# Roundings, copies and results of a fused cross-attention and feed-forward kernel, put in another order at its end

### What is the reference?

```python
x = x + cross_attention(layernorm(x), ctx)      # 32 heads, 8 key/value groups, head size 128
x = x + ffn(layernorm(x))

def act_quant(x):                               # per row, to 8-bit integers
    scale = 127.0 / clip(max(abs(x), -1), EPS)
    return clip(round(x * scale), -128.0, 127.0) / scale

def weight_quant(w):                            # to -1, 0, 1 times one scale
    scale = clip(mean(abs(w)), EPS)
    return clip(round(w / scale), -1.0, 1.0) * scale

def bitlinear(x, w):
    return act_quant(x) @ weight_quant(w).T

def ffn(x):                                     # 512 -> 1376 -> 512
    return bitlinear(silu(bitlinear(x, w_gate)) * bitlinear(x, w_up), w_down)
```

### Which lines change?

`round_x` and `int_x` of tile 1 are put earlier among the last attention units, and so is the clearing of the padding of `hq`. In the feed-forward steps of tiles 3 to 6, `int_x` is put ahead of `result`; in that of tile 2, ahead of `h_max_of`. In the step of tile 7, tile 6's `round_h` and `int_h` are put ahead of tile 7's own work. The last tile's maximum is taken in three parts rather than two; the right part of its rounding, and the copy of the right part of its transpose, are done by VectorE, and `result` of tile 5 stands behind that rounding, `result` of tile 6 behind that copy. TensorE's order is as before.

```diff
--- before.py
+++ after.py
@@ -84,7 +84,7 @@
 
 H_DEQS = (slice(10, 11), slice(13, 14))
 X_MAX, X_SCALE, X_INV, X_DEQ, X_DEQ_G, X_DEQ_U = slice(0, 1), slice(1, 2), slice(3, 4), slice(4, 6), slice(4, 5), slice(5, 6)
-H_MAX, H_SCALE, H_INV, H_MAX_A, H_MAX_B = (slice(i, i + 1) for i in (6, 7, 9, 11, 12))
+H_MAX, H_SCALE, H_INV = (slice(i, i + 1) for i in (6, 7, 9))
 
 
 def abs_in_unit(n):
@@ -178,6 +178,7 @@
         fsum, wsc, winv = fstat[:, 0:3], fstat[:, 4:7], fstat[:, 8:11]
         xn = sb("xn", [P, 2, HID], F32)
         fq = sb("fq", [P, 2, 16], F32)
+        h_max_parts = sb("h_max_parts", [P, 3], F32)
         magic_col = sb("magic_col", [P, 1], F32)
 
 
@@ -312,6 +313,7 @@
         d_mm, res_done = sems("d_mm res_done")
         xqt_in, hqt_in = sems("xqt_in0 xqt_in1"), sems("hqt_in0 hqt_in1")
         pad_done, h_pool_done = sems("pad_done h_pool_done")
+        h_last_rounded, hqt_last = sems("h_last_rounded hqt_last")
 
         def need(eng, s, count):
 
@@ -774,30 +776,28 @@
 
             def last_round_h():
                 act.wait_ge(h_inv_done, TILES)
-                for chunks in LAST_PARTS:
-                    cols = slice(chunks[0] * P, min((chunks[-1] + 1) * P, FF))
-                    act.activation(hid[:, 1, cols], hid[:, 1, cols], ACT.Identity, scale=fq[:, 1, H_INV],
-                                   bias=magic_col[:, :]).then_inc(h_rounded, 1)
+                cols = slice(0, LAST_PARTS[1][0] * P)
+                act.activation(hid[:, 1, cols], hid[:, 1, cols], ACT.Identity, scale=fq[:, 1, H_INV],
+                               bias=magic_col[:, :]).then_inc(h_rounded, 1)
 
             def last_copy_hqt():
                 last = hqt[:, 1, :, :].rearrange("p c r -> p (c r)")
                 b = LAST_PARTS[1]
                 act.wait_ge(hqt_mm, 1)
                 act.activation(last[:, 0:b[0] * P], b_pt[:, 0:b[0] * P // 2].bitcast(BF16), ACT.Copy).then_inc(hqt_done, 1)
-                act.wait_ge(hqt_mm, 2)
-                full = len(b) - 1
-                act.activation(last[:, b[0] * P:b[-1] * P], b_ot[:, 0:full * P // 2].bitcast(BF16), ACT.Copy)
-                act.activation(last[0:FFL, b[-1] * P:FFC * P], b_ot[0:FFL, full * P // 2:(full + 1) * P // 2].bitcast(BF16),
-                               ACT.Copy).then_inc(hqt_done, 1)
 
             def ff_step(t, i):
+                if t == TILES - 1:
+                    round_h(t - 1, 1 - i)
                 if t < TILES:
                     silu(t, i, 0)
                 if t + 1 < TILES:
                     round_x(t + 1, 1 - i)
                 if t < TILES:
                     silu(t, i, 1)
+                if t < TILES - 1:
                     round_h(t - 1, 1 - i)
+                if t < TILES:
                     silu(t, i, 2)
                 if t + 2 < TILES:
                     x_norm(t + 2, i)
@@ -866,10 +866,10 @@
             exps(UNITS - 2)
             silu(0, 0, 0)
             silu(0, 0, 1)
+            round_x(1, 1)
             high_ot(UNITS - 3)
             silu(0, 0, 2)
             exps(UNITS - 1)
-            round_x(1, 1)
             high_ot(UNITS - 2)
             silu(0, 0, 3)
             copy_xqt(1, 1)
@@ -1180,13 +1180,13 @@
 
             def last_max(part):
 
-                cols = (slice(0, 2 * GUN), slice(2 * GUN, FF))[part]
-                dve.wait_ge(h_done, 4 * TILES - 2 + 2 * part)
-                dve.tensor_reduce(fq[:, 1, (H_MAX_A, H_MAX_B)[part]], hid[:, 1, cols], AX.X, ALU.max,
+                first, end = ((0, 2), (2, 3), (3, 4))[part]
+                dve.wait_ge(h_done, 4 * TILES - 4 + end)
+                dve.tensor_reduce(h_max_parts[:, part:part + 1], hid[:, 1, first * GUN:end * GUN], AX.X, ALU.max,
                                   apply_absolute_value=True).then_inc(h_part_max, 1)
-                if part == 1:
-                    dve.wait_ge(h_part_max, 2)
-                    dve.tensor_tensor(fq[:, 1, H_MAX], fq[:, 1, H_MAX_A], fq[:, 1, H_MAX_B], ALU.max).then_inc(h_max_done, 1)
+                if part == 2:
+                    dve.wait_ge(h_part_max, 3)
+                    dve.tensor_reduce(fq[:, 1, H_MAX], h_max_parts[:, :], AX.X, ALU.max).then_inc(h_max_done, 1)
 
             def h_scale(t, i):
                 dve.wait_ge(h_max_done, t + 1)
@@ -1200,10 +1200,23 @@
                 dve.tensor_scalar(hq[:, i, 0:FF], hid[:, i, :], MAGIC, None, ALU.subtract).then_inc(h_int_done, 1)
 
             def last_int_h():
-                for part, chunks in enumerate(LAST_PARTS):
-                    cols = slice(chunks[0] * P, min((chunks[-1] + 1) * P, FF))
-                    dve.wait_ge(h_rounded, TILES + part)
-                    dve.tensor_scalar(hq[:, 1, cols], hid[:, 1, cols], MAGIC, None, ALU.subtract).then_inc(h_int_done, 1)
+                at = LAST_PARTS[1][0] * P
+                dve.wait_ge(h_inv_done, TILES)
+                dve.tensor_scalar(hid[:, 1, at:FF], hid[:, 1, at:FF], fq[:, 1, H_INV], MAGIC, ALU.mult, ALU.add).then_inc(h_last_rounded, 1)
+                dve.wait_ge(h_rounded, TILES)
+                dve.wait_ge(hqt_in[1], 16 * (TILES // 2 - 1))
+                dve.tensor_scalar(hq[:, 1, 0:at], hid[:, 1, 0:at], MAGIC, None, ALU.subtract).then_inc(h_int_done, 1)
+                dve.wait_ge(h_last_rounded, 1)
+                dve.tensor_scalar(hq[:, 1, at:FF], hid[:, 1, at:FF], MAGIC, None, ALU.subtract).then_inc(h_int_done, 1)
+
+            def last_copy_hqt():
+                last = hqt[:, 1, :, :].rearrange("p c r -> p (c r)")
+                b = LAST_PARTS[1]
+                full = len(b) - 1
+                dve.wait_ge(hqt_mm, 2)
+                dve.tensor_copy(last[:, b[0] * P:b[-1] * P], b_ot[:, 0:full * P // 2].bitcast(BF16))
+                dve.tensor_copy(last[0:FFL, b[-1] * P:FFC * P],
+                                b_ot[0:FFL, full * P // 2:(full + 1) * P // 2].bitcast(BF16)).then_inc(hqt_last, 1)
 
             def result(t, i):
                 dve.wait_ge(d_mm, t + 1)
@@ -1224,28 +1237,36 @@
                     x_aggr(t + 2, i)
                 if t == 2:
                     gate_up(t, i, 0)
+                    int_x(t + 1, 1 - i)
                 if t < TILES:
                     h_max_of(t - 1, 1 - i)
                 elif t == TILES:
-                    last_max(1)
+                    last_max(2)
                 if t <= TILES:
                     h_scale(t - 1, 1 - i)
+                if t == TILES - 1:
+                    result(t - 3, 1 - i)
+                    int_h(t - 1, 1 - i)
+                if t == TILES:
+                    last_int_h()
                 if 2 < t < TILES:
                     gate_up(t, i, 0)
-                if t >= 3:
+                if 2 < t < TILES - 1:
+                    int_x(t + 1, 1 - i)
+                if t >= 3 and t != TILES - 1:
                     result(t - 3, 1 - i)
-                if t + 1 < TILES:
-                    int_x(t + 1, 1 - i)
+                if t == TILES:
+                    last_copy_hqt()
                 if t < TILES:
                     gate_up(t, i, 1)
                 if t == TILES - 1:
                     last_max(0)
-                if t < TILES and t - 1 in H_ON_DVE:
+                if t < TILES - 1 and t - 1 in H_ON_DVE:
                     int_h(t - 1, 1 - i)
-                elif t == TILES:
-                    last_int_h()
                 if t < TILES:
                     gate_up(t, i, 2)
+                if t == TILES - 1:
+                    last_max(1)
                 if t + 2 < TILES:
                     x_max(t + 2, i)
                 if t < TILES:
@@ -1366,12 +1387,13 @@
             x_aggr(2, 0)
             gate_up(0, 0, 2)
             row_max(UNITS - 1)
+            int_x(1, 1)
             x_stats(3, 1)
             add_out(UNITS - 3)
             x_aggr(3, 1)
             normalise(UNITS - 1)
-            int_x(1, 1)
             low_ot(UNITS - 2)
+            dve.memset(hq[:, :, FF:FFC * P], 0.0).then_inc(pad_done, 1)
             gate_up(0, 0, 3)
             h_max_of(0, 0)
             add_out(UNITS - 2)
@@ -1388,7 +1410,6 @@
             gate_up(1, 1, 2)
             gate_up(1, 1, 3)
             x_max(3, 1)
-            dve.memset(hq[:, :, FF:FFC * P], 0.0).then_inc(pad_done, 1)
             dve.wait_ge(acc_done, UNITS)
             for t in range(2, TILES + 3):
                 ff_step(t, t % 2)
@@ -1570,7 +1591,7 @@
                 need(pe, res_done, t)
                 for c in range(FFC):
                     if last and c == LAST_PARTS[1][0]:
-                        pe.wait_ge(hqt_done, 2)
+                        pe.wait_ge(hqt_last, 1)
                     w = P if c < FFC - 1 else FFL
                     at = 2 * FPAD + c * HID
                     m = pe.matmul(b_o[:, :], hqt[0:w, i, c, :], w_tern[0:w, at:at + HID],
```

### What did one profiled run look like?

One profiled execution on the slowest core, in us unless ns is written; L12 is line 12 of the kernel. 1 busy time (PEld: TensorE's weight loads), 2 busy tenths in 40 slices (PEclk: granted clock), 3 DMA queues, 4 the chain that ended last, 5 costly groups with the idle time before them and its releaser, 6 DMA issues.

```text
span 695.1 us, 15055 instructions
## 1 busy us (share of the span) xinstructions
PE 667.7 (96%) x4737; PEld 433.0 (62%) x4742; DVE 583.9 (84%) x1355; ACT 487.0 (70%) x1841; POOL 399.4 (57%) x533
## 2 busy tenths in 40 slices
PE   6978999999999999999999999999999999989896
PEld 5654666666666666666666666666666666655553
DVE  5999988688868886888779988999899987887885
ACT  6766768677876687678767786678776665675753
POOL 3765776555655665556555666666656666632440
PEclk7997999999999999999999999999999999999999
DMA  9596568657875798668655886588755565432334
GB/s 307 138 203 117 119 138 152 122 112 166 176 139 116 144 192 158 112 136 196 117 112 120 168 176 131 108 175 179 140 100 107 118 124 71 69 62 44 80 89 118
DMA packets 213632, 93.06 MB, mean 134 GB/s; under 512 B 196016, under 2 KB 196144, under 8 KB 213552
## 3 DMA queue, kind: packets, MB, share of 16 engines
q1 hardware_dynamic: 213552, 92.09, 64.9%
HBM read 42.60 MB, written 2.10 MB: 64 GB/s over the span
## 4 chain that ended last, share of the span: by engine, by line
PE 78%; DVE 11%; DMA 3%; issue 3%; ACT 2%; POOL 2%; SPq 1%; DVEq 0%; ACTq 0%; POOLq 0%
PE b_o L1401 7%; PE b_o L1403 7%; PE b_o L1402 7%; PE b_up L1401 4%; PE b_kv L1402 4%; PE b_kv L1401 4%; PE b_kv L1403 4%; PE b_up L1402 4%; PE b_up L1403 4%; PE b_q L1403 3%; PE b_q L1402 3%; PE b_q L1401 3%; PE b_pt L1401 3%; PE b_pt L1403 3%; PE b_pt L1402 3%
## 5 line engine op out<-in xcount | busy, mean ns | idle before, releaser
L711 ACT ACTIVATE prob<-b_s,s_neg,wstat 128x128 f32<-128x128 f32 x256 | 113.8, 454 | 76.9 <-DVE s_neg L1005 76.9
L1401 PE MATMUL b_o<-ws,ot 128*128 128x512 f16 x256 | 98.0, 383 | 2.3 <-DVE ot L1030 2.3
L1402 PE MATMUL b_o<-ws,ot 128*128 128x512 f16 x256 | 98.0, 383 | 0.0
L1403 PE MATMUL b_o<-ws,ot 128*128 128x512 f16 x256 | 98.0, 383 | 0.0
L585 POOL TENSOR_TENSOR qs<-qn,qs 128x512 f16<-128x512 f32 x64 | 75.4, 1179 | 38.6 <-DVE qs L999 38.6
L580 POOL TENSOR_TENSOR ks<-kn,ks 128x256 f16<-128x256 f32 x64 | 43.0, 671 | 70.2 <-DVE ks L1018 70.2
L590 POOL TENSOR_TENSOR ps<-prob,ps 128x512 f16<-128x512 f32 x64 | 74.3, 1161 | 9.0 <-DVE ps L1043 9.0
L1401 PE MATMUL b_up<-ws,kvt 128*128 128x256 f16 x256 | 71.4, 279 | 1.4 <-DVE kvt L893 1.4
L575 POOL TENSOR_TENSOR q_r<-q_v,half 128x4 f32<-128x4 f32 x64 | 69.6, 1087 | 5.0
L1402 PE MATMUL b_up<-ws,kvt 128*128 128x256 f16 x256 | 71.4, 279 | 0.0
L1403 PE MATMUL b_up<-ws,kvt 128*128 128x256 f16 x256 | 71.3, 278 | 0.0
(11 more groups left out here) (196 smaller groups left out, 2037.9 us busy)
## 6 DMA issues: line engine op xcount, KB each, us to landing
f_raw<-w_ffn SPq DMA_DIRECT2D x48, 352.0 KB, 3.4
w_raw<-w_attn SPq DMA_DIRECT2D x32, 336.0 KB, 3.8
w_raw<-w_attn SPq DMA_DIRECT2D x16, 352.0 KB, 3.9
w_raw<-w_attn SPq DMA_DIRECT2D x16, 256.0 KB, 3.2
acc<-x SPq DMA_DIRECT2D x8, 256.0 KB, 3.2
ctx_raw<-ctx_t SPq DMA_DIRECT2D x8, 256.0 KB, 3.6
qt<-qs SPq DMA_TRANSPOSE x128, 2.7
y<-res SPq DMA_DIRECT2D x8, 256.0 KB, 2.7
```

What stands on the lines that cost most here:

```text
L711: e = act.activation(prob[:, i, :], b_s[:, i * P:(i + 1) * P], ACT.Exp, bias=s_neg[:, i:i + 1], scale=s_scale, accum_out=p_sum[:, i:i + 1])
L1401: pe.matmul(dst, hi, rhi, start=first, stop=False)
L1402: pe.matmul(dst, hi, rlo, start=False, stop=False)
L1403: return pe.matmul(dst, lo, rhi, start=False, stop=last)
```

### How fast was the old version?

| | us |
|---|---|
| time, median of 3 runs (lowest, highest) | 696.99 (696.44, 697.85) |
| the profiled execution: its time, its span | 696.87, 695.1 |
| busy in the span: PE, DVE, ACT, POOL | 667.7, 583.9, 487.0, 399.4 |
| PE busy in 640 to 680 (40 us) | 37.23 |
| PE busy in 680 to 690, 690 to 696 | 7.66, 1.79 |

### What was predicted before the run?

TensorE was taken as nearly always busy, with short waits and one serial tail setting the end; 2.7 us of tail less 1.1 gained made 1.6 us more, 698.6 us, between 696.5 and 701.2.

### Faster or slower?

Slower: a run takes 0.55% more time than it did.

| | before | after |
|---|---|---|
| time, median (lowest, highest; runs), us | 697.33 (696.44, 697.85; 4) | 700.76 (700.20, 702.07; 4) |
| ratio, 95% interval | 1 | 1.0055 (1.0042 to 1.0067) |
| the profiled execution: its time, its span | 696.87, 695.1 | 700.20, 698.4 |

The change makes the kernel 3.4 us slower. The profiled execution is divided here at two marks: VectorE's maximum of tile 1's inputs (`x_max`, 614.37 before and 614.62 after) and the reciprocal that ends the last tile's scale (684.28 and 685.06).

The account below looks back on a forecast made before the run.

Parts of the forecast that it names:

- The tail: Last tile: tile 5's and 6's results wait behind rounding and copy; last down product starts near 692.0, not 689.24, 2.7 us.
- The gain in the last attention units: Before tile 1's transpose: TensorE's 1.93 us wait goes, but late transposed probabilities limit the gain kept to about 1.0 us.
- The 1.1 us to be carried into the last tile: Net gain entering the last step: 1.0 us from attention, shorter feed-forward transfer waits, against about 0.6 us of VectorE waiting.
- the cost foreseen for VectorE: Tile 2's step: VectorE waits for tile 3's rounding before tile 1's maximum, about 0.6 us.
- The clock: In the tail: a lower granted clock after the longer idle stretch would make it worse; no size given.
- The way in which it could have ended faster: Feed-forward: earlier transfers remove all 2.7 us of TensorE's waits beside the 1.0, against a 2.6 tail: about 695.9 us; faster 0.15.

### Why was the prediction right in direction and range, and short in size?

The kernel became 3.4 us slower (ratio 1.0055, 1.0042 to 1.0067); the forecast was 1.6 us slower, with a range that held the time. The main cause is the order of VectorE's last work. The results of tiles 5 and 6, which free the one bank of the down product, were put behind the last rounding and behind VectorE's copy of the last transpose. With these two results alone put back, the time from the last scale's reciprocal to the end of the last result fell from 10.84 to 8.03 us (8.30 before the change) and the kernel took 696.21 us. The second cause is TensorE's clock: with the order left as changed but TensorE's three long waits filled with products that nobody reads, the kernel took 698.73 instead of 700.76 us.

**The tail** was forecast as 2.7 us: 1.6 us by tile 5's result behind the rounding, 1.1 us by the copy and tile 6's result behind it. The profile has 2.54, in two parts: 1.57 us, as the down product of tile 6 starts 2.90 us behind the reciprocal instead of 1.33, and 0.99 us from there to the start of the last product (4.62 us instead of 3.63); what follows was 0.02 us shorter. The reasoning held: tile 6's integers were ready earlier, but what set the start of its product was the bank, and VectorE works in the order written. VectorE's copy was put at about 0.7 us; its two parts took 0.49 and 0.21. The Trainium skill, page "PSUM — Partial Sum Buffer", section "Engine vs sequencer instructions", says that "ScalarE/VectorE/GpSimdE queues are strict FIFO". This trace agrees: tile 5's down product had ended by 684.97, its own scale was ready by 672.37, and VectorE was through with the last tile's scale by 685.33; yet the result waited behind the roundings until 687.07, 0.35 us of which VectorE stood idle for ScalarE's half.

**The gain in the last attention units** was forecast as 1.0 us: 1.93 us of waiting for tile 1's integers would go, but the last unit's transposed probabilities would arrive too late for more. The last unit's product moved from 630.86 to 630.22, in an execution that was 0.25 us later up to the maximum of tile 1's inputs: 0.9 us. The limit was the one named: the transfer of the probabilities was issued at 626.91 and took 3.3 us, and the first weight load of that product waited 0.3 us for it.

**The 1.1 us to be carried into the last tile** (the 1.0 us, plus waits for transfers that go, less 0.6 us of VectorE's) did not arrive, and this is the step that failed: the forecast put the clock at nothing ahead of the tail. The last scale was ready 0.78 us later than before, 0.53 us later when counted from the maximum of tile 1's inputs. The early transfers did remove TensorE's short waits for transfers, and the cost foreseen for VectorE, about 0.6 us for tile 3's integers ahead of tile 1's maximum, is there: with those integers alone put back this stretch was 0.6 to 0.9 us shorter than in the kernels that had the clock too. That cost left VectorE little of its gain: the product that TensorE waited for came 35.62 us behind the maximum of tile 1's inputs instead of 35.93. TensorE met it early and stood still for 2.10 us at once instead of for 0.76, 0.21 and 0.85 us. Behind that wait the granted clock fell to 0.50, the 1.2 GHz level, and tile 1's down product took 4.06 us on the chain of waits where tile 2's took 2.38: 1.68 us. Without them the stretch would have been 1.15 us shorter than before, about the forecast gain. In the kernels in which the clock held there and only results or fillers had been changed, it was 0.6 to 1.2 us shorter.

**The clock** was named in the forecast, for the tail, but not priced, and it acted earlier as well. It is no fixed cost of one place. In the profile of the changed kernel the product behind the 2.10 us wait is slow and the one behind the tail's wait of 2.99 us is not. With the first wait filled, the first product ran at full speed and the one in the tail took 4.05 us instead of 2.54, and the kernel still took 700.68 us. With the results put back, the first product ran at full speed behind an unfilled 2.10 us. In the seven profiled executions, one of each kernel, each of the three drops after 606 us stood next to a wait of 2.10 or 2.99 us, and the three kernels whose longest wait there was 1.93 us or less had none; so a long wait made the drop possible, not certain. Filling all three was worth 2.0 us, and no product was slow in the execution that was profiled. But with the results put back the filled first wait gained nothing more (696.34 us with it, 696.21 without), so what that wait costs on average is not known. The Trainium skill, page "TensorE: Matmul & The Clock Gate", section "HAM oscillation — how this bites in real kernels", has the same effect: waits between groups of matmuls send the array back to the lower clock, and the next group runs slowly. This trace agrees, with 4.23 against 2.54 us for eleven equal matmuls; here one wait of 2.10 us was enough in one execution, and not in another.

Together: 2.54 us for the order, less 1.15 us gained, and 1.68 us for the clock make 3.07 us; with the 0.25 us that the profiled execution was late at its opening, these are the 3.3 us between the two spans. The 1.15 us are what the profile leaves, so the sum has to close. By these figures the forecast's own terms, tail and gain, come to 1.4 us, near its 1.6; most of the rest came from the clock, which it had not priced, and the time stayed inside the range by the range's width (its upper end was 701.2). What decides at which wait the clock falls in a given execution was not settled, nor how often each of them is hit, since one execution of each kernel was profiled.

**The way in which it could have ended faster** was that the early transfers remove all of TensorE's waits in the feed-forward, 2.7 us. Of these 0.85 us were a wait for VectorE's `hid`, which no transfer removes, and it grew. A kernel that is faster than before came only with the order of results undone: with the results put back and the 2.1 us wait filled the kernel took 696.34 us, ratio 0.9981 (0.9971 to 0.9992).

### What carries over to other kernels?

Before an operation is put ahead of another on an in-order engine, ask which semaphore the one behind it releases: a result of 0.74 us that frees the only bank of a product should not stand behind 1.8 us of rounding, however urgent the rounding looks. Where early transfers take short waits off TensorE but another engine keeps its pace, the waits can gather into one, and a long wait can cost the clock of the product behind it as well; price that, and look at the granted clock behind each long wait in the profile after. Products into an unused bank are a cheap test of whether the clock is part of a loss.

### What did the runs show of the hardware?

A wait of TensorE of 2.10 us, with matmuls back to back on both sides, was followed by the lower clock in one kernel and not in another, and so was one of 2.99 us. Where the clock fell, a down product of eleven matmuls took 4.05 and 4.23 us in two kernels instead of 2.54, and in a third 4.85. In the kernel with tile 3's integers put back the lower clock held through tile 6's product and the transposes behind it and cost 2.88 us in that execution. VectorE copied 128x640 of bf16 out of PSUM in 0.49 us, ScalarE in 0.70.
